# The first expert stage on chosen experts only: rows scattered by expert, then gathered in the next attention layer

### What is the reference?

```python
x = layernorm(x + L0_attn(x))                      # 16 heads, not causal: "layer a"
# L0_ffn: causal attention (layer b), then 8 experts, 2 of them chosen per token
x2 = x + causal_attention(layernorm(x) * w1 + b1)
nx2 = layernorm(x2) * w2 + b2
vals, idx = top_k(nx2 @ gate_W, 2)
gates = sum(one_hot(idx, 8) * softmax(vals)[..., None])
for e in range(8):                                 # hidden width 512
    h = gelu(nx2 @ fc1_w[e].T + fc1_b[e])
    moe += (h @ fc2_w[e].T + fc2_b[e]) * gates[e]
x = layernorm(x + (x2 + moe))
x = layernorm(x + L1_attn(x))                      # causal: "layer c"
x = layernorm(x + L1_ffn(x))                       # 16 gated experts, 4 chosen, and a shared one
```

### What does the change do?

The router moves into layer b: two turns after a sequence has left layer b's tail, VectorE norms its rows, TensorE makes the logits, VectorE ranks the experts, and four small matmuls count each token's place among those of its expert. GpSimd scatters each normed row twice by indirect DMA, 128 rows at a time, into a region of its expert in device memory, which has been filled with zeros by 64 DMAs in layer a. A new stage takes the place of e1: it counts the tiles of 512 rows that each expert has, and runs 23 tiles (16 and up to 7 for what is left over), each with its own expert's weights, loaded and split per tile. Layer c gathers two rows of a token by indirect DMA, adds them, times their gates, to the rows of before, norms the sum, and goes on as it did; its pipeline is one turn longer. The split of each product into three matmuls is kept.

```diff
+ROUTE = {"stats": 1, "norm": 3, "turn": 15, "logits": 0, "rank": 1, "place": 8, "index": 9, "send": 11}
...
+                    if route and t.n == 0:
+                        if t.i is None and t.c == 0:
+                            sp.wait_ge(zero_set, 1)
+                        per = PIECES // B
+                        for n in range(per):
+                            sp.dma_start(one_piece(t.local(), n, per), m.zeros[:]).then_inc(zeroed, 16)
...
+            def gather(t, tile):
...
+                    pool.wait_ge(x_loaded[at], t.used(48))
+                    x = m.x_in[:, at]
+                    pool.tensor_tensor(x, x, m.more[:, at], ALU.add).then_inc(more_added, 1)
+                for k in range(2):
+                    index = m.route_in[:, at, 4 + 2 * tile + k:5 + 2 * tile + k].bitcast(U32)
+                    pool.indirect_dma_start(m.gathered[:, at, tile, k, :], None, rt.slots_y, bass.IndirectOffsetOnAxis(ap=index, axis=0)).then_inc(gathered[at], 16)
...
+            def scatter(t, tile):
+                b = t.local()
+                if tile == 0:
+                    if positive(count := b.counted(1, 0)):
+                        pool.wait_ge(carried, count)
+                    pool.wait_ge(indexed, b.counted(1, 1))
+                    pool.tensor_tensor(m.carry_route[:], m.neg_half[:], m.neg_half[:], ALU.add).then_inc(carried, 1)
...
+                for k in range(2):
+                    index = m.route_row[:, b.r, 4 + 2 * tile + k:5 + 2 * tile + k].bitcast(U32)
+                    pool.indirect_dma_start(rt.slots_x, bass.IndirectOffsetOnAxis(ap=index, axis=0), m.rows[:, b.r, tile, :], None).then_inc(scattered[b.r], 16)
...
+                    if t.there() and t.layer.combine and s in (0, 2):
+                        gather(t, s // 2)
...
+                    if rt2.there() and rt2.layer.route and s in (ROUTE["send"], ROUTE["send"] + 2):
+                        scatter(rt2, (s - ROUTE["send"]) // 2)
...
+            def place_rows(rt2):
...
+                pe.matmul(out, tri, tally[:, 1:1 + NT, :], start=True, stop=False, skip_group_check=True)
+                pe.matmul(ps_small[:, 1, 0:NE], ones, tally[:, 0, :], start=False, stop=True, skip_group_check=True)
+                pe.matmul(ps_small[:, 1, NE:2 * NE], ones, tally[:, 0, :], start=False, stop=False, skip_group_check=True)
+                pe.matmul(ps_small[:, 1, NE:2 * NE], ones, tally[:, 1, :], start=False, stop=True, skip_group_check=True).then_inc(placed, 1)
...
+            def rank_rows(b, part):
+                shape = [P, NT, NE, NE]
+                others, own = m.logits[:].unsqueeze(2).to_broadcast(shape), m.logits[:].unsqueeze(3).to_broadcast(shape)
+                if part == 0:
+                    dve.wait_ge(scored, b.counted(1, 1))
+                    dve.tensor_copy(m.logits[:], ps_small[:, 1, 0:NT * NE].rearrange("p (t e) -> p t e", t=NT)).then_inc(logits_read, 1)
+                    dve.wait_ge(logits_read, b.counted(1, 1))
+                    dve.tensor_tensor(m.greater[:], others, own, ALU.is_gt).then_inc(ranked, 1)
+                    dve.tensor_tensor(m.equal[:], others, own, ALU.is_equal).then_inc(ranked, 1)
+                if part == 1:
+                    if b.i is None and b.c == 0:
+                        dve.wait_ge(const_loaded, 32)
+                    dve.wait_ge(ranked, b.counted(RANKS, 2))
+                    before = rt.table("before").rearrange("p (e f) -> p e f", e=NE).unsqueeze(1).to_broadcast(shape)
+                    dve.tensor_tensor(m.equal[:], m.equal[:], before, ALU.mult).then_inc(ranked, 1)
+                    dve.wait_ge(ranked, b.counted(RANKS, 3))
+                    dve.tensor_tensor(m.greater[:], m.greater[:], m.equal[:], ALU.add).then_inc(ranked, 1)
+                if part == 2:
+                    dve.wait_ge(ranked, b.counted(RANKS, 4))
+                    dve.tensor_reduce(m.rank[:], m.greater[:], AX.X, ALU.add).then_inc(ranked, 1)
+                    dve.wait_ge(ranked, b.counted(RANKS, 5))
+                    if positive(count := b.counted(1, 1 - RING)):
+                        dve.wait_ge(placed, count)
+                    dve.tensor_scalar(rt.tally[:, b.r, 1:1 + NT, :], m.rank[:], 2.0, None, ALU.is_lt).then_inc(chosen_ready, 1)
+                    shape = [P, NT, 2, NE]
+                    picked = rt.table("picked").rearrange("p (t k e) -> p t k e", t=NT, k=2)
+                    dve.tensor_tensor(m.picked[:], m.rank[:].unsqueeze(2).to_broadcast(shape), picked, ALU.is_equal).then_inc(picked_ready, 1)
...
+            def index_rows(b):
+                dve.wait_ge(placed, b.counted(1, 1))
+                dve.tensor_tensor(m.position[:], ps_small[:, 1, 0:NT * NE].rearrange("p (t e) -> p t e", t=NT),
+                                  rt.table("region").rearrange("p (t e) -> p t e", t=NT), ALU.add).then_inc(placed_read, 1)
+                if b.i is not None or b.c >= RING:
+                    dve.wait_ge(scattered[b.r], b.back(RING).used(64))
+                if positive(count := b.counted(16, 16 * (1 - RING))):
+                    dve.wait_ge(picks_stored, count)
+                dve.wait_ge(masked_logits, b.counted(1, 1))
+                dve.tensor_reduce(m.route_row[:, b.r, 0:4].rearrange("p (t k) -> p t k", t=NT), m.masked_logit[:], AX.X, ALU.add)
+                dve.wait_ge(placed_read, b.counted(1, 1))
+                dve.tensor_tensor(m.masked_at[:], m.picked[:], m.position[:].unsqueeze(2).to_broadcast([P, NT, 2, NE]), ALU.mult).then_inc(indexing, 1)
+                dve.wait_ge(indexing, b.counted(2, 1))
+                dve.tensor_reduce(m.slot[:], m.masked_at[:], AX.X, ALU.add).then_inc(indexing, 1)
+                dve.wait_ge(indexing, b.counted(2, 2))
+                dve.tensor_copy(m.route_row[:, b.r, 4:8].bitcast(I32).rearrange("p (t k) -> p t k", t=NT), m.slot[:]).then_inc(indexed, 1)
...
+            def mix(t):
+                b = t.local()
+                dve.wait_ge(more_added, b.counted(1, 1))
+                dve.wait_ge(gathered[t.r], t.used(64))
+                if positive(count := b.counted(NT, 0)):
+                    dve.wait_ge(in_normed, count)
+                for tile in range(NT):
+                    dve.scalar_tensor_tensor(m.mixture[:, tile, :], m.gathered[:, t.r, tile, 0, :], m.route_in[:, t.r, 2 * tile:2 * tile + 1], m.x_in[:, t.r, tile, :],
+                                             ALU.mult, ALU.add).then_inc(mixing, 1)
+                for tile in range(NT):
+                    dve.wait_ge(mixing, b.counted(NT, tile + 1))
+                    ins = dve.scalar_tensor_tensor(m.mixture[:, tile, :], m.gathered[:, t.r, tile, 1, :], m.route_in[:, t.r, 2 * tile + 1:2 * tile + 2], m.mixture[:, tile, :],
+                                                   ALU.mult, ALU.add)
+                ins.then_inc(mixed, 1)
+                dve.wait_ge(mixed, b.counted(1, 1))
...
+TILE = 512
+NTILES = B * S * 2 // TILE + 7
+NE = 8
+REGION = B * S
+SPARE = NE * REGION
+ROWS = SPARE + 7 * TILE
+PIECES = 64
...
+            for n in range(NTILES + 4):
+                t = Turn(None, n, NTILES, TRING)
+                if t.there():
+                    if positive(count := t.counted(1, 1 - TRING)):
+                        sp.wait_ge(y_copied, count)
+                    at = sp.value_load(rows[0:1, t.c:t.c + 1], min_val=0, max_val=ROWS - TILE)
+                    sp.dma_start(x_in[:, t.r], rt.slots_x[bass.ds(at, TILE), :].rearrange("(p t) d -> p t d", p=P)).then_inc(x_loaded[t.r], 16)
+                    e = sp.value_load(experts[0:1, t.c:t.c + 1], min_val=0, max_val=NE - 1)
+                    sp.dma_start(w_raw[:, t.r], rt.w["weights"][bass.ds(e, 1)].rearrange("a p k -> p (a k)")).then_inc(w_loaded[t.r], 16)
+                b = t.back(4)
+                if b.there():
+                    sp.wait_ge(rows_done, b.counted(1, 1))
+                    sp.dma_start(y_v[b.c], y_rows[:, b.r]).then_inc(stored[b.r], 16)
...
+            def first_products(b, c):
+                if c == 0:
+                    pe.wait_ge(lo_ready, b.counted(1, 1))
+                    pe.wait_ge(first_split, b.counted(1, 1))
+                if positive(count := b.counted(C, c + 1 - C)):
+                    pe.wait_ge(activated, count)
+                q = b.r % 2
+                pe.matmul(ps_h[:, c, :], w_hi[:, q, 0, c, :], x_hi[:, q], start=True, stop=False)
+                pe.matmul(ps_h[:, c, :], w_hi[:, q, 0, c, :], x_lo[:, q], start=False, stop=False)
+                pe.matmul(ps_h[:, c, :], w_lo[:, q, 0, c, :], x_hi[:, q], start=False, stop=True).then_inc(first_done, 1)
+            def second_products(b, c):
+                q = b.r % 2
+                if c == 0:
+                    pe.wait_ge(second_split, b.counted(1, 1))
+                    if positive(count := b.counted(1, -1)):
+                        pe.wait_ge(y_copied, count)
+                pe.wait_ge(rest_done, b.counted(C, c + 1))
```

(169 more changed lines are left out.)

343 lines of the change are left out of this document (326 added, 17 removed).

### What did one profiled run look like?

The page is one execution under the profiler, slowest core; times in us unless marked ns, Lnnn a source line. Parts: engine busy times, 40 slices in busy tenths (PEclk is TensorE's granted clock), DMA queues, the critical chain, the costliest instruction groups (busy, mean ns, idle before and its releaser), DMA issues. The chain is left out here.

```text
span 1746.8 us, 33509 instructions
## 1 busy us (share of the span) xinstructions
PE 1551.4 (89%) x10241; PEld 1151.4 (66%) x10304; DVE 1292.9 (74%) x2825; ACT 1012.9 (58%) x1831; POOL 429.0 (25%) x723
## 2 busy tenths in 40 slices
PE   3999999999999839999999994999999739999997
PEld 2676676677777628778878873677777525555554
DVE  4788888777777447999989982677677447878775
ACT  1666676666666528888878881566666433333331
POOL 4000001255555421222212201334434400000000
PEclk9999999999999959999999995999999969999999
DMA  2111111212221140000000002212112030000000
GB/s 83 26 46 32 44 31 46 49 44 59 49 51 48 35 147 19 1 25 25 25 26 19 18 7 67 52 43 64 44 42 57 16 124 1 19 19 19 18 13 23
DMA packets 100713, 68.83 MB, mean 39 GB/s; under 512 B 9776, under 2 KB 98032, under 8 KB 100336
## 3 DMA queue, kind: packets, MB, share of 16 engines
q1 hardware_dynamic: 95328, 57.45, 12.9%
q10 hardware_dynamic: 4544, 6.26, 1.0%
q0 software_dynamic: 720, 3.67, 0.6%
HBM read 35.89 MB, written 10.49 MB: 27 GB/s over the span
## 5 line engine op out<-in xcount | busy, mean ns | idle before, releaser
L736 DVE TENSOR_REDUCE ab_neg_max<-ab_ps_max 128x2 f32<-128x512 f32 (+1 forms) x448 | 299.1, 687 | 108.3 <-PE ab_ps_max L532 58.8
L654 ACT ACTIVATE ab_probs<-ab_ps_exp 128x512 f32<-128x512 f32 (+1 forms) x512 | 270.6, 544 | 121.6 <-PE ab_ps_exp L514 63.9
L532 PE MATMUL ab_ps_max<-k_blocks,ab_q_stack 128*128 128x512 f32 x448 | 212.9, 477 | 22.2 <-DMA k_blocks<-ab_k_stack 18.2
L1468 DVE TENSOR_TENSOR e_hidden_lo<-e_hidden,e_hidden_hi 128x512 fp32r<-128x512 f32 x256 | 186.5, 745 | 36.2 <-ACT e_hidden_hi L1245 30.4
L514 PE MATMUL ab_ps_exp<-ab_q_shift,k_blocks 128*128 128x256 f32 x768 | 201.8, 320 | 3.1 <-ACT ab_probs L654 1.5
L1240 ACT ACTIVATE e_hidden<-e_ps_h,e_b_hidden 128x512 f32<-128x512 f32 x256 | 176.1, 688 | 44.1 <-PE e_ps_h L1128 38.6
L1126 PE MATMUL e_ps_h<-e_x_hi,e_w_hi 128*128 128x512 f32 (+1 forms) x464 | 186.4, 402 | 2.2 <-ACT e_hidden L1240 2.2
L1128 PE MATMUL e_ps_h<-e_x_hi,e_w_lo 128*128 128x512 f32 (+1 forms) x464 | 183.6, 396 | 0.0
L1127 PE MATMUL e_ps_h<-e_x_lo,e_w_hi 128*128 128x512 f32 (+1 forms) x464 | 183.5, 395 | 0.0
L736 DVE TENSOR_REDUCE c_neg_max<-c_ps_max 128x2 f32<-128x512 f32 (+1 forms) x192 | 129.2, 688 | 66.7 <-PE c_ps_max L537 40.5
L1238 ACT ACTIVATE e_hidden<-e_ps_h 128x512 f32<-128x512 f32 (+1 forms) x104 | 62.0, 597 | 196.0 <-PE e_ps_h L1128 195.9
(11 more groups left out here) (253 smaller groups left out, 3527.4 us busy)
## 6 DMA issues: line engine op xcount, KB each, us to landing
k_blocks<-ab_k_stack SPq DMA_DIRECT2D x64, 128.0 KB, 2.4
k_blocks<-c_k_stack SPq DMA_DIRECT2D x64, 128.0 KB, 2.4
e_x_res<-after_stage SPq DMA_DIRECT2D x24, 256.0 KB, 3.4
k_blocks<-ab_k_stack SPq DMA_DIRECT2D x128, 32.0 KB, 2.0
after_stage<-ab_y_out SPq DMA_DIRECT2D x32, 128.0 KB, 2.1
e_x_in<-after_stage SPq DMA_DIRECT2D x16, 256.0 KB, 3.3
e_w_raw<-in_e_first ACTq DMA_DIRECT2D x7, 512.0 KB, 7.0
ab_x_in<-x SPq DMA_DIRECT2D x16, 128.0 KB, 2.3
```

The source lines that it names most:

```text
L532: ins = pe.matmul(bank, queries, blocks, start=True, stop=not causal, skip_group_check=True)
L654: act.activation(m.probs[:, h % (2 * WG), 0:b.layer.EW], ps_exp[:, h % 2, 0:b.layer.EW], ACT.Exp, scale=SCALE).then_inc(exp_done, 1)
L736: dve.tensor_reduce(m.neg_max[:, qt, GH * G + heads.start:GH * G + heads.stop], ps_max[:, n % 2, :].rearrange("p (h k) -> p h k", h=nh), A ...
L1468: dve.tensor_tensor(hidden_lo[:, c % HR, :], hidden[:, c % HR, :], hidden_hi[:, c % HR, :].bitcast(F32), ALU.subtract).then_inc(rest_done, 1)
```

### How long did it take before?

| what | value |
|---|---|
| time, median of 3 (lowest to highest) | 1748.24 us (1743.94 to 1748.6) |
| the profiled execution: its own time, its span | 1748.53 us, 1746.8 us |
| busy share of the span: PE, DVE, ACT, POOL | 89%, 74%, 58%, 25% |
| idle time of POOL ahead of masks in layer b (380 to 560 us) | 68.7 us, on ACT's exponentials |
| POOL mask of two heads in layer b | 637 ns each, 82 in 180 us |
| POOL addition, 128x512, in e1 | 1407 ns |
| DVE per 128x128: norm statistics, norm application | 280 ns, 340 ns |
| DVE comparison and addition, 128x256, in e1's router | 419 ns, 1516 ns |
| DMA from the device memory: 256 KB input of e1, 512 KB weight piece of e1 | 3.3 us, 7.0 us from issue to landing |

### What happened to the run time?

The kernel now needs 4.6% less time.

The kernel takes 1666.1 us (median of 4 runs, 1664.67 to 1667.06), before 1747.36 us in the same comparison: a ratio of 0.9537, 95% interval 0.9521 to 0.9554. It is 81 us faster. The profiled execution has a span of 1665.4 us.

A forecast was written before the change was run, and what follows sets the result against it. The prediction took the kernel, where the change acts, as bound by TensorE with VectorE close behind. From 1748 us it took 175 for the expert stage and added 45 for layer b and 30 for layer c: 1648, predicted 1650, range 1600 to 1710.

The forecast's parts named there:

- -175: Expert stage: 435 us before, 260 us forecast with tiles, so 175 us saved.
- +45: Layer b: about 2.5 us more for each of 12 turns, plus some 15 us of drain turns.
- +30 us: Layer c: gathers and one more turn to fill the pipeline add 30 us.
- 7 to 8 us of TensorE: Expert stage: a tile's 24 matmuls (6.1 us) and eight transposes take TensorE 7 to 8 us.
- loads issued only one turn ahead: Expert stage: about 1 MB a tile, loaded one turn ahead; a turn was taken as 9 us.
- the start of the stage at 25 us: Expert stage: tables and first loads take 25 us before the turns.
- 9 us for each of 26 turns: Expert stage: 23 tiles and 3 turns to drain, at 9 us each.
- let VectorE pass TensorE: Layer b: the router's 6 us on VectorE make it pass TensorE, about 2.5 us more a turn.
- 15 us for two more turns at the end: End of layer b: two drain turns add some 15 us.
- room on VectorE: Layer c: VectorE, busy 14.95 of 20 us, has room for the added work.
- GpSimd's total: Layer b: GpSimd goes from 9 us a turn to some 15, with scatters between the masks.
- an indirect DMA that holds GpSimd for 5 us: Layers b and c: four a turn make turns 27 to 28 us, ending near 1850 us; chance of slower 0.08.

### Why the prediction came out near the time

It forecast 1650 us and a range of 1600 to 1710; 1666.1 lies in it, and the direction is right. The sum was nearer than its terms, which missed on both sides: -175, +45 and +30 us were forecast for the expert stage, the layers a and b, and layer c, and -249, +96 and +72 were measured. That the misses, 74 us one way and 93 the other, nearly cancelled is luck.

**The main cause of the outcome** is the smaller number of products in the expert stage: it made the kernel 81 us faster (1747.4 to 1666.1 us) although the attention layers took 167 us more. Tiles of chosen rows take 23 x 24 matmuls where all experts on all tokens took 1536 (8 blocks of 32 chunks, 6 each), and the stage fell from 439 to 190 us. Run with 64 tiles, as many rows as before, the new stage took 487 us and the kernel 1967.

**The expert stage: right in mechanism, its size missed.** TensorE's products were to set the time of a tile, and they do (busy for 18.6 of 20 us). A tile was put at 7 to 8 us of TensorE, raised to 9 for loads issued only one turn ahead, and the start of the stage at 25 us. Measured are 7.2 us a tile, and 7.25 for each of the 41 tiles added in the run with 64. From 780 to 880 us no wait for a load shows: the weights of a tile, 514.5 KB, landed 4.1 us after issue (median), inside the turn, and TensorE's matmuls waited 7.3 us of 100, for VectorE. The stage took 190 us where 260 were forecast: 13 from its first load to the first product, and 177 from there where 9 us for each of 26 turns made 234. The other 4 us of the 74 come from the old stage, read as 435 us where the loads of the identity matrices give 439.

**Layer b: the wrong wait was priced.** The forecast let VectorE pass TensorE and add 2.5 us to each of 12 turns (one turn is one sequence's step of the pipeline), and 15 us for two more turns at the end. A turn gained 5.3 us (17.7 to 23.0) and the end of the layer 30, and VectorE was never full (14 to 17 of 20 us). TensorE, which had waited for almost nothing, now waited in a fixed order of work: 23.1 us in 240 for masks that stand behind the scatters on GpSimd, and a little for VectorE's work behind the ranking of the experts, a wait that grew to 11.5 us in 220 once the scatters were away. With plain stores in place of the scatters a turn took 21.3 us and the whole 33 us less; with three short instructions of the ranking away as well, 20.2 us and 10 us less again. So the router with plain stores costs some 3.6 us a turn, and the scatters 1.8 on top. At the end of the layer the scatters come in rows of four, 5 us a sequence, and plain stores took 15 of the 30 us away. Of the 2.5 us a turn that remained in the last of these kernels, some 1.3 go with TensorE's own work (busy for 18.9 us a turn, before 17.6, with eight more small products and transposes), and 0.9 are its waits for VectorE (9.5 us in 220). No run took TensorE's added work away, so that share is a reading of the trace only.

**Layer c: room on VectorE was the wrong question.** The forecast looked at VectorE, found room, and added 30 us for gathers and one more turn. VectorE did have room: with plain loads in the gathers' place, its mixing and norm kept, a turn took 19.3 us against 18.7 before the change. With gathers it took 23.3, and the kernel 61.5 us more. GpSimd's total was foreseen (some 15 us a turn in layer b, where 14.2 were measured), its place in the order was not priced: two gathers hold it for 2.5 us ahead of a mask that TensorE needs, and TensorE waited 31.4 us for masks in 240. Additions on GpSimd of about that length in the gathers' place, with no indirect DMA, brought the time back (1671.4 us). Of the 4.0 us that a turn lost to the gathers, TensorE's longer wait for masks is some 2.9. The rest goes along with slower matmuls: with as many of them in a turn, TensorE was busy for 19.3 us a turn with gathers and 18.0 with plain loads, at a mean granted clock of 0.94 and 1.00 over 240 us. That the clock is all of this rest is not shown.

The forecast also named a rival, an indirect DMA that holds GpSimd for 5 us. It did not come: one takes 0.95 to 1.0 us and 0.3 of issue, some 1.25 us together. But two of these ahead of a mask sufficed to lengthen the turns.

The Trainium skill, "DMA: Bandwidth & Descriptors", section "SWDGE vs HWDGE vs iDMA", states that for a DMA issued from GpSimd the descriptors are computed by GpSimd's own cores, and for one issued from SP by hardware. This case's trace agrees: a gather shows 0.95 us of busy GpSimd, and the same bytes as plain loads from SP none.

### What carries over to other kernels?

Count the products first: they set a stage that is bound by TensorE, and the tile form itself need not be faster. An indirect DMA costs its issuing engine time in order, so look at what stands behind it there: here gathers of 1.25 us each, two at a time ahead of a mask, cost the kernel 61 us, though GpSimd was idle for over a third of the time in that layer. When work is moved into a pipelined stage, price it by which instruction is next in each engine's order and who waits for that, not by the engine's share of busy time.

### What did the runs show of the hardware?

VectorE slows beside GpSimd's arithmetic. In the tail of layer b after the change, two norm applications (128x128 each) take 1.42 us at 663.62, where GpSimd's addition of 128x256 runs from 663.50 and a mask from 664.33, and 0.60 at 694.07, where GpSimd runs nothing. The slow pair ends at 665.04, 0.08 us after the mask, as if it had waited for it; a pair of another sequence, at 681.20, does the same (1.42 us, and 0.08 us after its mask). VectorE's timeline:

```profile
663.62 1.42 DVE L952 TENSOR_SCALAR ab_rows<-ab_y_out,ab_mean_var_rt,ab_rstd_rt 128x128 f32<-128x128 f32 x2 [0.36 <-POOL ab_rstd_rt L584]
...
694.07 0.60 DVE L952 TENSOR_SCALAR ab_rows<-ab_y_out,ab_mean_var_rt,ab_rstd_rt 128x128 f32<-128x128 f32 x2 [0.41 <-POOL ab_rstd_rt L584]
```

and GpSimd's:

```profile
663.50 0.72 POOL L590 TENSOR_TENSOR ab_x_res<-ab_x_res,b_wide 128x256 f32<-128x256 f32 x1
...
664.33 0.63 POOL L515 TENSOR_SCALAR_AFFINE_SELECT ab_probs<-ab_probs 128x512 f32<-128x512 f32 x1
...
676.36 0.98 POOL L546 DMA_INDIRECT routing_slots_x<-ab_rows,ab_route_row  x1 [0.17 <-POOL ab_probs L515]
677.65 1.02 POOL L546 DMA_INDIRECT routing_slots_x<-ab_rows,ab_route_row  x1 [0.30 <-issue]
...
692.26 0.96 POOL L546 DMA_INDIRECT routing_slots_x<-ab_rows,ab_route_row  x1 [0.30 <-issue]
693.23 0.73 POOL L584 TENSOR_TENSOR ab_rstd_rt<-ab_var_eps_rt,ab_neg_half 128x2 f32<-128x2 f32 x1
696.56 0.19 POOL L541 TENSOR_TENSOR ab_carry_route<-ab_neg_half 128x2 f32<-128x2 f32 x1 [2.60 <-DVE ab_route_row L1010]
```

The Trainium skill, "GPSIMD Engine Reference", section "Key points", states that the two engines share their way to SBUF and contend in some forms of VectorE's instructions; the 1.42 against 0.60 us agree with that, though no run here tells this from another cause of the slowing. Beside indirect DMAs no such slowing shows: VectorE's four instructions of the ranking on 128x128 take 0.28 to 0.29 us each from 677.01 to 678.16, during scatters, where the first of them takes 0.66 us at 661.28, beside a mask.
